# Another order of ScalarE's and VectorE's steps, and another PSUM layout of the output tiles, in a fused layer-norm, autocorrelation and octonion feed-forward kernel

## The chip, the cores and the metric

The kernel runs on one core of a Trainium2 chip. The core has a matrix engine (TensorE, PE in the profile), a vector engine (VectorE, DVE), a scalar engine (ScalarE, ACT), GpSimd (POOL) and SyncE (SP), which here only issues DMAs. Each engine works through its own program in order, and semaphores tie the programs together. The metric is the device time of the whole kernel in microseconds (us).

## The reference

x is one sequence of 2048 rows and 1024 columns, f32. The result is x plus an attention part plus a feed-forward part, both of the layer norm of x:

```python
x = L0_attn_x
xn = _layernorm(x, axis=-1)
x = x + _L0_attn_ref(xn) + _L0_ffn_ref(xn, L0_ffn_w_gate, L0_ffn_w_up, L0_ffn_w_down)

def oct_ternary_linear(xp, W):
    Wq = ternary_dequant(W)                      # sign and zero, times the mean of |W|
    M = jnp.einsum('jik,jod->koid', S_OCT, Wq)   # octonion product table, 8x8x8
    return jnp.einsum('...id,koid->...ko', xp, M)

gate = oct_ternary_linear(xp, w_gate).reshape(B, T, -1)
up = oct_ternary_linear(xp, w_up).reshape(B, T, -1)
h = jax.nn.silu(gate) * up
out = oct_ternary_linear(hp, w_down).reshape(B, T, D)
```

w_gate and w_up are 8 x 342 x 128 (hidden, input), w_down is 8 x 128 x 342. The attention part correlates each row with its own shifts, takes the six strongest, and sums the shifted rows with softmax weights. The kernel takes the unshifted row alone for it, and bounds every other shift by a small power-spectrum computation; a row that misses the bound would go to a slow branch at the end.

## The kernel before

**Tiling.** The rows come in G = 8 groups of 256 (T), each of two tiles of 128 rows (P). The 342 hidden rows come in three chunks c = 0, 1, 2, of 114, 114 and 114 rows or one fewer (CH = 114). The octonion product is done by a fast scheme: some products are made first (the first half of a unit), their four sums are mixed by eight additions on VectorE inside PSUM, and the other products are added on top (the second half). Every operand exists as a high and a low f16 part, so each product is two matmuls.

**Units.** The work is a list of units, each of which owns two PSUM banks; unit n has pair n % 4 of the four. For block g:

- G(g,c,Y) and U(g,c,Y): gate and up products of chunk c, half Y of the eight octonion parts. 16 matmuls of 256 columns in each half of the unit.
- N(g,t): the down products and output of tile t of group g. 96 matmuls of 128 columns in each half of the unit.
- X(g,0) and X(g,1): transposes of the normalised rows of group g, and their operands.
- F(g): the bound of the attention part. T and S units, at the start, make the ternary weights and their scale.

Block g (1 to 7) runs, for each chunk c, G(g,c,0), U(g,c,0), G(g,c,1), U(g,c,1), with others set in between. In what follows a block's units are called by their last two numbers. The order in blocks 1 to 6 is G00, U00, G01, U01, G10, N0, U10, X0, G11, U11, G20, N1, U20, X1, G21, U21, F, where N0 and N1 are of group g-1, and X0, X1 and F of group g+1. Block 0 has the weight units among its own, and block 7 has no X and F. In the timelines here block 2 begins near 205 us and block 3 near 272 us; block 1 begins near 138 us.

**Order on the engines.** Nothing is scheduled by a program: each engine walks over n, the place in the list, and does at n what is due, in the order in which its loop is written.

- TensorE (lines 343 to 424): at n the first half of unit n, then the second half of unit n-2. Before the first half it waits until the unit four places earlier has given its banks free; before the second half it waits for y_done, VectorE's eight additions.
- VectorE (lines 810 to 878): the first four additions of unit n (lines 734 to 738, they read the copy pk), then what ends unit n-2 (line 838: the product h of a U unit; lines 849 and 850: the output of an N unit), then the second four additions (lines 750 to 782). X units have lines 727 to 732, 758 to 766, 817 and 871 (the low parts of the operands). dot (line 693) is a dot product of the two halves of a normalised row, for the bound.
- ScalarE (lines 507 to 608): the copy pk out of PSUM at n (line 568, or 562 for X), silu of the G unit n-2 (lines 593 to 596), the high f16 part of h of the U unit n-3 (line 539, "high part"), the high f16 part of h's sums (line 526, "rounding", at the place that the table round_at gives), the operand sums of X (line 579, "X sums"), z = x(1+rstd) for the output (line 515, at the place in z_at), the normalising of the next group's rows in place (line 464, norm_at), row sums and variances.
- GpSimd (lines 980 to 1001): for each U unit four additions of h (lines 990, 991, 995, 996, after which hs_done is set), and the two low parts (lines 998 and 1001). Line 1001 needs the rounding of line 526. Before U00 of a block it also makes rstd (lines 964 to 977), which the normalising waits for.

The tables' rules before: normalise, with both dots, at N0, ahead of everything else there; round_at of U00 at place + 5, that is at U10; z_at of N0 at N0 + 1 (U10) and of N1 at N1 + 3 (G21). The PSUM layout of an N unit before is the natural order of the output columns: sum s (0 to 3) and half Y at column 256 s + 128 Y of the pair.

Of the kernel before, what the change touches and what calls it, by code (L numbers as in the profile page):

```python
def octonion_ffn_attention_kernel(nc, x, w_gate, w_up, w_down, dft, lag, out):
# [7 lines left out]
    P = 128  # L9
    ROWS, D = x.shape  # L10
# [87 lines left out]
    for g in range(2, G):  # L98
# [4 lines left out]
        norm_at[place["N", b - 1, 0]] = g  # L103
    dot_at[place["T", 1, 0]], dot_at[place["S", 1]] = (0, 0), (0, 1)
# [18 lines left out]
    with ctx:  # L123
# [157 lines left out]
        def _(pe):  # L281
# [40 lines left out]
            def down(n, u, which, chunks=range(NC)):  # L322

# [3 lines left out]
                for c in chunks:  # L327
# [4 lines left out]
                    for Y in range(2):  # L332
                        for i, (s, slot, form) in enumerate(table[Y]):
                            for level in range(2):
                                at = T * (s % 2) + P * Y
                                last = nc.tensor.matmul(acc[:, n % 4, s // 2, at:at + P], operand(g, c, t, form, level),  # L336
                                                        wd[0:WIDE[c], slot, c, :], start=which == 0 and c == 0 and s // 2 not in seen,
                                                        stop=c == NC - 1 and Y == 1 and i % 4 == 3 and level == 1, skip_group_check=which == 1)
                                seen.add(s // 2)
# [87 lines left out]
        def _(act):  # L427
# [79 lines left out]
            for n in range(N + 8):  # L507
                if n in norm_at and n < N and units[n][0] == "N":
                    normalise(norm_at[n], 0)
                    normalise(norm_at[n], 1)  # L510
                if n in z_at:
                    g, t = z_at[n]
                    k = NT * g + t
                    act.wait_ge(zx_in[t], 16 * (g + 1))
                    nc.scalar.activation(zx[:, t, :], zx[:, t, :], ACT.Identity, bias=nmrs[:, k:k + 1], scale=onep[:, k:k + 1]).then_inc(z_done, 1)
                if n in round_at:
# [9 lines left out]
                    nc.scalar.activation(half_of(g, c, NJ + 4 * Y, 0), by_tile(sums), ACT.Copy).then_inc(hhs_done if m < LAST else tail_high, 1)  # L526
                if 3 <= n < N + 3 and units[n - 3][0] == "U":
# [11 lines left out]
                    nc.scalar.activation(half_of(g, c, 4 * Y, 0), by_tile(h), ACT.Copy).then_inc(hhi_done, 1)  # L539
# [497 lines left out]
```

## Time and profile before

| | us |
|---|---|
| three runs | 638.42, 639.18, 639.96 |
| median | 639.18 |
| the profiled execution | 638.42 |
| its span, first to last instruction | 636.6 |
| TensorE, VectorE, GpSimd and ScalarE busy | 559.4, 540.0, 457.6 and 357.2 |

How to read it: the execution that was profiled is the fastest of the three, 0.76 us under the median, and 1.8 us of it lie outside the span. The busy times are sums over the whole span. In the view of slices each character is 15.9 us, and a digit is tenths of busy time (or of TensorE's full clock). In a timeline each row is one instruction or a run of like ones: start, length, engine, line, operation, out<-in, how many, and in brackets how long the engine sat idle before it and who released it.

### The profile page before, as it was taken

To read this page: it belongs to the slowest core of one execution; us is meant where nothing else is said; L and a number is where in the kernel's file an instruction comes from. 1 tells how busy PE (TensorE), PEld (TensorE's weight loads), DVE (VectorE), ACT (ScalarE), POOL (GpSimd) and SP (SyncE) were. 2 spreads that over 40 slices of the span, in tenths; PEclk is the share of its full clock that TensorE was granted. 3 is DMA by queue.
4 is the path that set the end of the run, shared out by engine and by line. 5 is a ranking of instruction groups with operands and counts; after the bars stand their busy time and mean duration, and the time that the engine had idled before them with its cause. 6 is when DMAs were issued, how large, how long until landed. Compare 5 with 4: busy or idle time off the path is not lost.

```text
span 636.6 us, 15791 instructions
## 1 busy us (share of the span) xinstructions
PE 559.4 (88%) x6416; PEld 506.8 (80%) x6416; DVE 540.0 (85%) x1293; ACT 357.2 (56%) x503; POOL 457.6 (72%) x356
## 2 busy tenths in 40 slices
PE   0495846938999999999999999999999999999996
PEld 0374634727998899989998999899989998899896
DVE  1998779898989988998988898989899889976864
ACT  4757364537545764586547665575467545553441
POOL 2004837465967999599977997699779986987930
PEclk9777988969999999999999999999999999999999
DMA  9420002001023001120203010300130011002021
GB/s 234 112 68 0 1 1 67 1 0 68 2 68 132 3 2 68 52 83 3 67 2 133 3 60 8 134 1 22 49 133 1 3 67 43 27 2 67 2 69 67
DMA packets 10233, 30.63 MB, mean 48 GB/s; under 512 B 912, under 2 KB 4016, under 8 KB 10160
## 3 DMA queue, kind: packets, MB, share of 16 engines
q1 hardware_dynamic: 9200, 28.22, 13.5%
q10 hardware_dynamic: 960, 1.40, 0.9%
q8 instruction: 50, 0.82, 0.6%
q14 instruction: 23, 0.19, 0.1%
HBM read 21.23 MB, written 8.39 MB: 47 GB/s over the span
## 4 chain that ended last, share of the span: by engine, by line
POOL 47%; issue 28%; DVE 9%; PE 9%; ACT 4%; DMA 1%; POOLq 0%; SPq 0%; ACTq 0%; DVEq 0%
POOL hop L1001 13%; POOL hs L995 9%; POOL hs L996 8%; POOL hs L991 8%; POOL hs L990 6%; PE acc L336 5%; PE acc L318 2%; PE acc L311 2%; DMA xr<-in_x 1%; DVE zx L671 1%; POOL r L966 1%; DVE wd L685 1%; DVE hx L838 1%; ACT junk L459 1%; DVE xop L817 1%
## 5 line engine op out<-in xcount | busy, mean ns | idle before, releaser
L336 PE MATMUL acc<-wd,hop 114*128 114x128 f16 (+1 forms) x2944 | 169.6, 219 | 0.3 <-DVE acc L756 0.2
L336 PEld LDWEIGHTS acc<-wd,hop 114*128 114x128 f16 (+1 forms) x2944 | 166.6, 98 | 1.4 <-DVE acc L756 0.8
L990 POOL TENSOR_TENSOR hs<-hx 114x512 f32<-114x512 f32 x47 | 60.1, 1279 | 94.7 <-DVE hx L838 93.9
L1001 POOL TENSOR_TENSOR hop<-hs,hop 114x1024 f16<-114x1024 f32 x46 | 98.5, 2141 | 36.6 <-ACT hop L526 36.6
L311 PE MATMUL acc<-xop,wg 128*128 128x256 f16 x768 | 98.1, 285 | 19.5 <-DVE zx L671 10.3
L318 PE MATMUL acc<-xop,wg 128*128 128x256 f16 x768 | 94.9, 278 | 16.7 <-DVE acc L774 11.5
L568 ACT ACTIVATE pk<-acc 114x512 f32<-114x512 f32 (+1 forms) x112 | 65.7, 588 | 68.5 <-PE acc L336 34.9
L311 PEld LDWEIGHTS acc<-xop,wg 128*128 128x128 f16 x768 | 77.0, 102 | 32.7 <-DVE zx L671 10.8
L318 PEld LDWEIGHTS acc<-xop,wg 128*128 128x128 f16 x768 | 75.6, 100 | 29.7 <-DVE acc L774 12.5
L998 POOL TENSOR_TENSOR hop<-hx,hop 114x1024 f16<-114x1024 f32 x46 | 99.1, 2154 | 0.0
L311 PE MATMUL acc<-xop,wu 128*128 128x256 f16 x768 | 93.6, 276 | 3.7 <-DVE xop L871 2.9
L318 PE MATMUL acc<-xop,wu 128*128 128x256 f16 x768 | 91.8, 273 | 3.9 <-DVE acc L774 2.9
L539 ACT ACTIVATE hop<-hx 114x1024 f16<-114x1024 f32 x46 | 48.6, 1056 | 73.9 <-DVE hx L838 73.9
L734 DVE TENSOR_TENSOR bd<-acc,pk 114x256 f32<-114x256 f32 (+1 forms) x112 | 47.0, 420 | 48.1 <-ACT pk L568 48.1
L311 PEld LDWEIGHTS acc<-xop,wu 128*128 128x128 f16 x768 | 75.8, 99 | 14.1 <-DVE xop L871 3.2
L318 PEld LDWEIGHTS acc<-xop,wu 128*128 128x128 f16 x768 | 73.8, 98 | 14.6 <-DVE acc L774 3.6
L526 ACT ACTIVATE hop<-hs 114x1024 f16<-114x1024 f32 x46 | 48.5, 1055 | 46.9 <-POOL hs L996 46.9
L838 DVE SCALAR_TENSOR_TENSOR hx<-hx,few,acc 114x1024 f32<-114x1024 f32 x47 | 59.8, 1272 | 6.4 <-PE acc L318 3.3
L995 POOL TENSOR_TENSOR hs<-hs 114x512 f32<-114x512 f32 x47 | 62.4, 1328 | 3.7
L996 POOL TENSOR_TENSOR hs<-hs 114x512 f32<-114x512 f32 x47 | 62.4, 1328 | 0.0
L991 POOL TENSOR_TENSOR hs<-hx 114x512 f32<-114x512 f32 x47 | 60.0, 1277 | 0.0
L738 DVE TENSOR_TENSOR acc<-acc,pk 114x256 f32<-114x256 f32 (+1 forms) x112 | 47.3, 422 | 0.0
(133 smaller groups left out, 824.3 us busy)
## 6 DMA issues: line engine op xcount, KB each, us to landing
xr<-in_x SPq DMA_DIRECT2D x16, 512.0 KB, 4.8
zx<-in_x SPq DMA_DIRECT2D x16, 512.0 KB, 3.7
out_y<-zx SPq DMA_DIRECT2D x16, 512.0 KB, 2.9
hop<-in_w_down SPq DMA_DIRECT2D x1, 1364.0 KB, 18.1
hop<-in_w_gate ACTq DMA_DIRECT2D x1, 1152.0 KB
hop<-in_w_up SPq DMA_DIRECT2D x1, 1152.0 KB
hop<-in_w_gate ACTq DMA_DIRECT2D x1, 192.0 KB
hop<-in_w_up SPq DMA_DIRECT2D x1, 192.0 KB
```

Of the source, the lines that this page charges most:

```text
L311: last = nc.tensor.matmul(acc[:, n % 4, s // 2, T * (s % 2):T * (s % 2 + 1)], wm[:, c, slot, :], xop[:, g % 2, form, level, :], start=s // ...
L318: last = nc.tensor.matmul(acc[:, n % 4, s // 2, T * (s % 2):T * (s % 2 + 1)], wm[:, c, slot, :], xop[:, g % 2, form, level, :], start=Fals ...
L336: last = nc.tensor.matmul(acc[:, n % 4, s // 2, at:at + P], operand(g, c, t, form, level), wd[0:WIDE[c], slot, c, :], start=which == 0 and ...
L539: nc.scalar.activation(half_of(g, c, 4 * Y, 0), by_tile(h), ACT.Copy).then_inc(hhi_done, 1)
L568: nc.scalar.activation(pk[0:rows, q % 2, :, :], pair[0:rows, :, T:2 * T], ACT.Copy).then_inc(copied, 1)
L838: nc.vector.scalar_tensor_tensor(hx[0:CH, m % 4, :, :], hx[0:CH, m % 4, :, :], (hsc, nhsc)[v[3]][0:CH, :], bank_pair(n - 2, CH).rearrange( ...
L990: nc.gpsimd.tensor_tensor(hs[:, 4:8:2, :], h[:, 0:4:2, :], h[:, 1:4:2, :], ALU.add)
L991: nc.gpsimd.tensor_tensor(hs[:, 5:8:2, :], h[:, 0:4:2, :], h[:, 1:4:2, :], ALU.subtract).then_inc(hpair_done, 1)
L995: nc.gpsimd.tensor_tensor(hs[:, 0:2, :], hs[:, 4:6, :], hs[:, 6:8, :], ALU.add).then_inc(hs_done, 1)
L996: nc.gpsimd.tensor_tensor(hs[:, 2:4, :], hs[:, 4:6, :], hs[:, 6:8, :], ALU.subtract).then_inc(hs_done, 1)
L998: nc.gpsimd.tensor_tensor(half_of(g, c, 4 * Y, 1), by_tile(h), half_of(g, c, 4 * Y, 0), ALU.subtract).then_inc(h_free, 1)
L1001: nc.gpsimd.tensor_tensor(half_of(g, c, NJ + 4 * Y, 1), by_tile(hs[:, 0:4, :]), half_of(g, c, NJ + 4 * Y, 0), ALU.subtract).then_inc(h_rea ...
```

## The change

It has five parts.

1. **Layout of N units.** The sum s of half Y stands at bank Y, columns 128 s. Every addition, and the copy pk, of an N unit then reads and writes two runs of 128 columns, one in each bank, and the output of an N unit takes three instructions (512, 384 and 128 columns) and not two (896 and 128).
2. **Normalise and dots.** ScalarE's normalising stays at N0 but stands at the end of what is done there. The two dots go from N0 to the end of X0 and the end of X1 on VectorE.
3. **Rounding of U00.** It stands one place earlier, at N0 and ahead of the copy pk there.
4. **z.** It stands behind the rounding at the same place, and z of N0 moves from U10 to G11. z of N(7,0) moves to an earlier place in the tail.
5. **X sums.** At the place after an X unit they stand ahead of the copy pk of that place, and not behind it.

```diff
@@ tables @@
+        dot_at[place["X", g, 0]], dot_at[place["X", g, 1]] = (g, 0), (g, 1)
...
-        late = 6 if g == 0 or c == 2 else 4 if (c, Y, g) == (1, 0, G - 1) else 5
+        late = 6 if g == 0 or c == 2 else 4 if (c, Y) == (0, 0) or (c, Y, g) == (1, 0, G - 1) else 5
...
-        z_at[place["N", g, t] + (t if g == G - 1 else 1 if t == 0 else 2 if g == G - 2 else 3)] = (g, t)
+        z_at[place["N", g, t] + (3 if (g, t) < (G - 2, 1) else 2 if g == G - 2 else 1) if (g, t) != (G - 1, 0) else place["-", 2]] = (g, t)
@@ down, TensorE @@
-                                at = T * (s % 2) + P * Y
-                                last = nc.tensor.matmul(acc[:, n % 4, s // 2, at:at + P], operand(g, c, t, form, level),
+                                last = nc.tensor.matmul(acc[:, n % 4, Y, P * s:P * (s + 1)], operand(g, c, t, form, level),
@@ ScalarE @@
-                if n in norm_at and n < N and units[n][0] == "N":
-                    normalise(norm_at[n], 0)
-                    normalise(norm_at[n], 1)
-                if n in z_at:
...
                 if n in round_at:
...
+                if n in z_at:
...
+                if 1 <= n <= N and units[n - 1][0] == "X":
+                    u = units[n - 1]
+                    act.wait_ge(y_done, 4 * quad_no[u] + 4)
+                    nc.scalar.activation(xop[:, u[1] % 2, NJ + 4 * u[2]:NJ + 4 * u[2] + 4, 0, :],
...
-                if n in norm_at and n < N and units[n][0] != "N":
+                if n in norm_at:
                     normalise(norm_at[n], 0)
                     normalise(norm_at[n], 1)
@@ VectorE @@
-                if n in norm_at and kind == "N":
-                    dot(norm_at[n], 0)
-                    dot(norm_at[n], 1)
...
-                        nc.vector.scalar_tensor_tensor(res[:, 0:most], pair[:, 0:most], osc[:, :], res[:, 0:most], ALU.mult, ALU.add)
-                        nc.vector.scalar_tensor_tensor(res[:, most:D], pair[:, most:D], nosc[:, :], res[:, most:D], ALU.mult, ALU.add).then_inc(out_done, 1)
+                        nc.vector.scalar_tensor_tensor(res[:, 0, :, :], pair[:, 0, :, :], osc[:, :], res[:, 0, :, :], ALU.mult, ALU.add)
+                        nc.vector.scalar_tensor_tensor(res[:, 1, 0:3, :], pair[:, 1, 0:3, :], osc[:, :], res[:, 1, 0:3, :], ALU.mult, ALU.add)
+                        nc.vector.scalar_tensor_tensor(res[:, 1, 3, :], pair[:, 1, 3, :], nosc[:, :], res[:, 1, 3, :], ALU.mult, ALU.add).then_inc(out_done, 1)
```

The first place is ScalarE from silu of G01 to the copy of G11, in a block from 1 to 6. hop<-hs is the rounding, xr<-xr the normalising, pk<-acc 128x512 the copy of N0 (and, with xop<-acc behind it, of X0), hop<-hx the high part of h, zx<-zx is z. Before:

```order
L596 ACTIVATE hx<-acc,few 114x1024
L464 ACTIVATE xr<-xr,nmrs,rs 128x1024 x2
L568 ACTIVATE pk<-acc 128x512
L515 ACTIVATE zx<-zx,nmrs,onep 128x1024
L526 ACTIVATE hop<-hs 114x2x4x128
L539 ACTIVATE hop<-hx 114x2x4x128
L568 ACTIVATE pk<-acc 114x512
L593 ACTIVATE hx<-acc,few 114x768
L594 ACTIVATE hx<-acc,few 114x256
L562 ACTIVATE pk<-acc 128x512
L563 ACTIVATE xop<-acc 128x4x256
L526 ACTIVATE hop<-hs 114x2x4x128
```

After, to the end of the same stretch (the copy of G11 is the last row):

```order
L595 ACTIVATE hx<-acc,few 114x1024
L517 ACTIVATE hop<-hs 114x2x4x128
L569 ACTIVATE pk<-acc 128x512
L463 ACTIVATE xr<-xr,nmrs,rs 128x1024 x2
L535 ACTIVATE hop<-hx 114x2x4x128
L572 ACTIVATE pk<-acc 114x512
...
L517 ACTIVATE hop<-hs 114x2x4x128
L522 ACTIVATE zx<-zx,nmrs,onep 128x1024
L539 ACTIVATE xop<-acc 128x4x256
L572 ACTIVATE pk<-acc 114x512
```

The rounding of U00 moved from the fifth row to the second, ahead of the copy of N0, and the normalising and z moved behind it.

The second place is ScalarE at the start of the program, over X(0,0) and X(0,1). The row with hx,few<-hop 114x3072 is the sum of |w_up|. Before:

```order
L562 ACTIVATE pk<-acc 128x512
L563 ACTIVATE xop<-acc 128x4x256
L562 ACTIVATE pk<-acc 128x512
L563 ACTIVATE xop<-acc 128x4x256
L579 ACTIVATE xop<-acc 128x4x256
L474 ACTIVATE hx,few<-hop 114x3072
L579 ACTIVATE xop<-acc 128x4x256
```

After:

```order
L563 ACTIVATE pk<-acc 128x512
L564 ACTIVATE xop<-acc 128x4x256
L539 ACTIVATE xop<-acc 128x4x256
L563 ACTIVATE pk<-acc 128x512
L564 ACTIVATE xop<-acc 128x4x256
L539 ACTIVATE xop<-acc 128x4x256
L473 ACTIVATE hx,few<-hop 114x3072
```

The X sums of X(0,0) moved ahead of the copy and the high part of X(0,1), and those of X(0,1) ahead of the sum of |w_up|.

The third place is VectorE from the last additions of X0 to the product h of U10 in the place of G11; dj,dots<-xr is a dot. After the change:

```order
L770 TENSOR_TENSOR acc<-acc,bd 128x256
L849 SCALAR_TENSOR_TENSOR zx<-acc,few,zx 128x4x128
L850 SCALAR_TENSOR_TENSOR zx<-acc,few,zx 128x3x128
L851 SCALAR_TENSOR_TENSOR zx<-acc,few,zx 128x128
L692 SCALAR_TENSOR_TENSOR dj,dots<-xr 128x512
L738 TENSOR_TENSOR bd<-acc,pk 114x256
L739 TENSOR_TENSOR acc<-acc,pk 114x256
L740 TENSOR_TENSOR bd<-acc,pk 114x256
L742 TENSOR_TENSOR acc<-acc,pk 114x256
L839 SCALAR_TENSOR_TENSOR hx<-hx,few,acc 114x1024
```

Before, the output stood there in two rows, and no dot stood between it and the additions of G11.

## Rows read from the trace of the kernel before

**Rows 1.** The page: busy time of each engine, and the clock in 40 slices.

```profile
PE 559.4 (88%) x6416; PEld 506.8 (80%) x6416; DVE 540.0 (85%) x1293; ACT 357.2 (56%) x503; POOL 457.6 (72%) x356
...
PEclk9777988969999999999999999999999999999999
```

**Rows 2.** Timeline of TensorE in blocks 2 and 3, with columns as told above.

```profile
233.13 1.04 PE L378 MATMUL acc<-ident,xr 128*128 128x128 f32 x8
234.01 5.53 PE L336 MATMUL acc<-wd,hop 114*128 114x128 f16 x96
...
246.44 1.91 PE L318 MATMUL acc<-xop,wg 128*128 128x256 f16 x16
...
271.67 1.92 PE L318 MATMUL acc<-xop,wg 128*128 128x256 f16 x16 [0.73 <-DVE acc L782]
...
339.00 1.92 PE L318 MATMUL acc<-xop,wg 128*128 128x256 f16 x16 [0.73 <-DVE acc L782]
```

**Rows 3.** Timeline of ScalarE in block 2, over N0 and U10.

```profile
225.25 2.37 ACT L464 ACTIVATE xr<-xr,nmrs,rs 128x1024 f32<-128x1024 f32 x2 [0.99 <-POOL onep L977]
228.15 0.60 ACT L568 ACTIVATE pk<-acc 128x512 f32<-128x512 f32 x1 [0.53 <-PE acc L336]
...
231.19 1.06 ACT L526 ACTIVATE hop<-hs 114x1024 f16<-114x1024 f32 x1 [1.31 <-POOL hs L996]
```

**Rows 4.** Timeline of GpSimd in block 2.

```profile
227.76 1.72 POOL L995 TENSOR_TENSOR hs<-hs 114x512 f32<-114x512 f32 x1
229.44 1.72 POOL L996 TENSOR_TENSOR hs<-hs 114x512 f32<-114x512 f32 x1
...
270.35 1.27 POOL L990 TENSOR_TENSOR hs<-hx 114x512 f32<-114x512 f32 x1 [3.93 <-DVE hx L838]
```

**Rows 5.** Timeline of VectorE in block 2.

```profile
227.66 0.69 DVE L693 SCALAR_TENSOR_TENSOR dj<-xr 128x512 f16<-128x512 f32 x1 [1.62 <-ACT xr L464]
...
228.46 1.57 DVE L693 SCALAR_TENSOR_TENSOR dj<-xr 128x512 f16<-128x512 f32 x1
...
229.96 0.41 DVE L734 TENSOR_TENSOR bd<-acc,pk 128x256 f32<-128x256 f32 x1
...
242.01 0.42 DVE L734 TENSOR_TENSOR bd<-acc,pk 114x256 f32<-114x256 f32 x1
...
267.67 0.42 DVE L734 TENSOR_TENSOR bd<-acc,pk 114x256 f32<-114x256 f32 x1 [0.45 <-ACT pk L568]
```

**Rows 6.** Groups of instructions by line: busy us, mean ns, idle before.

```profile
L838 DVE SCALAR_TENSOR_TENSOR hx<-hx,few,acc 114x1024 f32<-114x1024 f32 x47 | 59.8, 1272 | 6.4 <-PE acc L318 3.3 <-ACT hx L596 3.1
...
L849 DVE SCALAR_TENSOR_TENSOR zx<-acc,few,zx 128x896 f32<-128x896 f32 x16 | 18.3, 1144 | 8.3 <-PE acc L336 8.3
```

**Rows 7.** Timelines of block 1: GpSimd's last sum of U00, ScalarE's copy of N0.

```profile
158.37 1.28 POOL L996 TENSOR_TENSOR hs<-hs 114x512 f32<-114x512 f32 x1
...
160.24 0.60 ACT L568 ACTIVATE pk<-acc 128x512 f32<-128x512 f32 x1 [0.94 <-PE acc L336]
```

**Rows 8.** Timelines of the start: ScalarE, then TensorE.

```profile
26.43 1.02 ACT L579 ACTIVATE xop<-acc 128x1024 f16<-128x1024 f32 x1 [2.55 <-DVE acc L766]
27.35 2.76 ACT L474 ACTIVATE hx<-hop 114x3072 f16<-114x3072 f32 x1
...
30.54 1.02 ACT L579 ACTIVATE xop<-acc 128x1024 f16<-128x1024 f32 x1 [0.35 <-DVE acc L766]
...
30.34 0.56 PE L406 MATMUL acc<-few,ones 128*128 128x2 f32 x2 [7.83 <-ACT hx L474]
32.97 6.55 PE L311 MATMUL acc<-xop,wg 128*128 128x256 f16 x32 [2.07 <-DVE xop L871]
```

**Rows 9.** Timelines of block 0 at G20: ScalarE, then TensorE.

```profile
105.27 0.58 ACT L568 ACTIVATE pk<-acc 114x512 f32<-114x512 f32 x1
106.08 1.02 ACT L579 ACTIVATE xop<-acc 128x1024 f16<-128x1024 f32 x1 [0.24 <-DVE acc L766]
...
108.75 1.92 PE L318 MATMUL acc<-xop,wg 128*128 128x256 f16 x16 [3.03 <-DVE acc L774]
```

More of the change, by code:

```diff
@@ L334, in down @@
                             for level in range(2):
-                                at = T * (s % 2) + P * Y
-                                last = nc.tensor.matmul(acc[:, n % 4, s // 2, at:at + P], operand(g, c, t, form, level),
-                                                        wd[0:WIDE[c], slot, c, :], start=which == 0 and c == 0 and s // 2 not in seen,
-                                                        stop=c == NC - 1 and Y == 1 and i % 4 == 3 and level == 1, skip_group_check=which == 1)
-                                seen.add(s // 2)
+                                last = nc.tensor.matmul(acc[:, n % 4, Y, P * s:P * (s + 1)], operand(g, c, t, form, level),
+                                                        wd[0:WIDE[c], slot, c, :], start=which == 0 and c == 0 and Y not in seen,
+                                                        stop=c == NC - 1 and i == 7 and level == 1, skip_group_check=which == 1)
+                                seen.add(Y)
                 if NC - 1 in chunks:
@@ L566, in _ @@
                             act.wait_ge(spec_mm, prod_no[u] + 1)
-                            rows = P if kind == "N" else CH
-                            nc.scalar.activation(pk[0:rows, q % 2, :, :], pair[0:rows, :, T:2 * T], ACT.Copy).then_inc(copied, 1)
+                            if kind == "N":
+                                nc.scalar.activation(pk[:, q % 2, :, :].rearrange("p y (i t) -> p y i t", t=P),
+                                                     pair.rearrange("p y (s t) -> p y s t", t=P)[:, :, 1::2, :], ACT.Copy).then_inc(copied, 1)
+                            else:
+                                nc.scalar.activation(pk[0:CH, q % 2, :, :], pair[0:CH, :, T:2 * T], ACT.Copy).then_inc(copied, 1)
                     if kind == "F":
@@ L575, in _ @@
                         absolute(2)
-                if 1 <= n <= N and units[n - 1][0] == "X":
-                    u = units[n - 1]
-                    act.wait_ge(y_done, 4 * quad_no[u] + 4)
-                    nc.scalar.activation(xop[:, u[1] % 2, NJ + 4 * u[2]:NJ + 4 * u[2] + 4, 0, :],
-                                         bank_pair(n - 1).rearrange("p b (i t) -> p (b i) t", t=T), ACT.Copy).then_inc(xhs_done, 1)
                 if 2 <= n < N + 2 and units[n - 2][0] == "G":
@@ L711, in quad_parts @@
                 rows = pair.shape[0]
-                four = [pair[:, i // 2, T * (i % 2):T * (i % 2 + 1)] for i in range(4)]
-                odd = [pk[0:rows, q % 2, i, :] for i in range(2)]
-                room = [bd[0:rows, q % 2, i, :] for i in range(2)]
+                if kind == "N":
+                    four = [pair[:, :, P * i:P * (i + 1)] for i in range(4)]
+                    odd = [pk[:, q % 2, :, P * i:P * (i + 1)] for i in range(2)]
+                    room = [bd[:, q % 2, :, P * i:P * (i + 1)] for i in range(2)]
+                else:
+                    four = [pair[:, i // 2, T * (i % 2):T * (i % 2 + 1)] for i in range(4)]
+                    odd = [pk[0:rows, q % 2, i, :] for i in range(2)]
+                    room = [bd[0:rows, q % 2, i, :] for i in range(2)]
                 return four, odd, room
```

14 lines of the change are left out of this document (7 added, 7 removed).

## The prediction

> **What bounds the kernel now.** I read the busy times and the clock first. TensorE is busy for 559.4 of 636.6 us, more than any other engine, and its clock is at full (2.4 GHz) in every slice from the eleventh on, while the start shows 7 and 8 tenths of it [rows 1]. So there are two regimes: a start of about 155 us, where TensorE waits often and the clock falls, and blocks 1 to 7, where it hardly waits. Then I read the timelines of one block, engine by engine. In block 2 the second half of N0 starts at 234.01, and that of G11 at 246.44, neither with a wait in brackets; the one wait that shows is 0.73 us before the second half of G21, for VectorE's additions [rows 2]. The next question is how much room the work ahead of each of these points has. ScalarE copies N0 at 228.15, as soon as TensorE has made it, and rounds the sums of U00 only at 231.19, when GpSimd releases it [rows 3]: GpSimd's last sum runs from 229.44 to 231.16 [rows 4]. VectorE begins its additions of N0 at 229.96, behind the two dots [rows 5]. From such a first addition to TensorE's start of a second half, with a product h in between, it takes 4.0 us: 267.67 [rows 5] to 271.67 [rows 2]. From 229.96 that gives 233.96, and TensorE starts at 234.01. So N0 has no room at all, though no wait is shown there. That is the place to look at.
>
> **The rounding ahead of the copy of N0, blocks 2 to 6.** ScalarE works in order. After the change it waits at the rounding until GpSimd has the sums of U00, with the copy of N0, the normalising and the high part of U01 queued behind it. VectorE waits for the copy, TensorE for VectorE. When are the sums ready? The two sums run beside the dots and take 1.72 us each [rows 4]; in block 1 the like one takes 1.28 [rows 7]. The dots leave this place, so the sums end 2 x 0.44 = 0.88 earlier, at 230.3. The rounding is 1.06 long [rows 3], and the next instruction starts about 0.1 before its end: copy at 231.3, done (0.60) at 231.9. VectorE's additions start there and not at 229.96, 1.9 late, and 4.0 later, at 235.9, TensorE can start the second half of N0: **+1.9** against 234.01. The normalising (2.37 for both rows [rows 3]) ends near 234.2, about 1.1 after TensorE reaches the transposes of X0 at 233.13 [rows 2]; these take 0.9 (to 234.01), so they are done before 235.9 and the wait for N0 is the last one. VectorE's two dots, which I took off this place, lie in its idle time now.
>
> **The dot and the three-part output ahead of G11.** From 229.96 VectorE runs on without a wait until the additions of G11 at 242.01 [rows 5], so these shift by 1.9. Right ahead of them stands the output of N0, and between the two now a dot. Alone a dot is 0.69 long [rows 5], about 0.6 net of the overlap with the next. The output's extra instruction: 896 columns take 1144 ns [rows 6] and 256 take 0.42 [rows 5], so a column costs 1.13 ns and an instruction 0.13; +0.13. The additions of G11 start at 242.01 + 1.94 + 0.6 + 0.13 = 244.7. Behind the first four additions comes the product h of U10, 1.27 long [rows 6]; an addition is (4.0 - 1.27) / 8 = 0.34, so h is done 4 x 0.34 + 1.27 = 2.6 after the first addition. Only then are U10's banks free for G20, whose first half stands ahead of the second half of G11. Before that was 242.01 + 2.6 = 244.6, and the second half of G11 started at 246.44, 1.8 later [rows 2]; now it is 247.3 and 249.1, so **+2.7** in all at this point. z at its new place stands behind the rounding of U01 and ends some 0.6 before the output wants it; I take 0 for it, and if that room is gone it costs what is missing. The X sums at G11 start when the additions of X0 are done and end about 1 before VectorE can take the copy: 0.
>
> **The dot ahead of G21.** The additions of G21 wait 0.45 for their copy at 267.67 [rows 5]. The dot and the extra instruction are 0.73, so they start 0.3 later, and TensorE, which already waits there [rows 2], starts 0.3 later: **+0.3**. GpSimd is idle for 3.93 before 270.35 [rows 4], so this dot runs alone. The X sums now stand ahead of that copy; they end just as TensorE has made G21, so 0 (0.1 at most).
>
> Together 3.0 a block. The rows repeat 67.3 us apart (271.67 and 339.00 [rows 2]) in blocks 2 to 6, so 5 x 3.0 = **+15.0**.
>
> **Block 1** is otherwise: the sums of U00 end at 159.65, before the copy's 160.24 [rows 7], so the copy is 0.4 late, while VectorE is rid of two dots (2.3 in block 2 [rows 5]) ahead of it. N0 gains what TensorE waited there, between 0 and 0.6; with the +0.3 at G21 I take **-0.3**. Block 7 has no normalising, no rstd on GpSimd and no X; its sums are ready in time: 0. In the tail, z of N(7,0) goes ahead of a rounding and delays GpSimd's last low part by 1.1 us, with about as much room before TensorE needs it: 0. The last output has one more instruction: **+0.1**.
>
> **The start.** The X sums of X(0,0) wait for VectorE until 26.43 [rows 8]. The copy and the high part of X(0,1), now queued behind, begin at 27.35 (where the sum of |w_up| followed the X sums before) and take about 1.5 (0.6 and 1.0, a little overlapped), so VectorE starts X(0,1) at 28.9 and not at 26.3, 2.6 late. The X sums of X(0,1) go from 30.54 to 33.1, and the sum of |w_up| behind them from 27.35 to 34.1; with 2.76 and the read of its accumulator it ends at 37.0. TensorE's matmul for the total moves from 30.34 to 37.1, and G(0,0,0) behind it from 32.97 to 37.5: **+4.5** at this point. ScalarE and VectorE get the up threshold 4.3 later; what follows is a chain of the three with no DMA in it that could cover: I take **+4.4**, with 2.6 and 6.7 as the ends. At G20 of block 0 the copy goes from 105.27 to behind the X sums of 106.08, to 107.0; VectorE's additions are 1.7 late, and TensorE waits for them already (3.03) [rows 9]: **+1.7**.
>
> **The layout of N.** TensorE issues the same matmuls, four in a row into the same 128 columns: 0. Nothing in the trace shows an addition over two runs of 128 columns. It has as many elements, so it can't be cheaper; at worst it costs a second fixed share, 0.13 for each of eight, 1.0 an N unit. The output of 896 columns crosses both banks with no step in its price [rows 6], which is the nearest row, so I take 0.
>
> **Sum.** 4.4 + 1.7 - 0.3 + 15.0 + 0.1 = 20.9, on the profiled execution 638.42 + 20.9 = 659.3; that execution is 0.76 under the median, so **660.0** for a median.
>
> **A rule beside it.** In rows 4 and 5 the second dot takes 1.57 where the first takes 0.69, while GpSimd's two sums take 1.72 each. The Trainium skill, "SBUF — State Buffer", section "Who interferes with whom", says that a VectorE instruction with two inputs in SBUF contends with a GpSimd instruction that reads SBUF. The trace agrees; the rule speaks for taking the dots from that place, and against any new place beside GpSimd's work, which is the second rival below.
>
> **Rivals.**
> - *The clock falls in the blocks.* TensorE gets gaps of 1.4, 0.5 and 0.9 in each of blocks 2 to 6. At the start, after 7.83 and 2.07 of waiting, 32 matmuls took 6.55 [rows 8]; after a gap of 3.03, 16 took 1.92, which is full speed [rows 9]. So a fall costs up to 6.55 - 3.6 = 3 us, and gaps of this size did not bring one there. With one in each block: 5 x 1.5 to 3, so 667 to 675. The Trainium skill, "TensorE: Matmul & The Clock Gate", Part 1, says that the array falls to half its clock when it idles; by it, this rival depends on how long the new gaps are.
> - *The dot ahead of G11 meets GpSimd.* GpSimd's low parts of U01 end about where it starts. If it meets them, it costs 1.57 and not 0.69, +0.9 a block: 664.5. The dot at G21 can't (3.93 idle).
> - *GpSimd is in time.* If in blocks 2 to 6 the sums of U00 are ready by 228.15, as in block 1, the 1.9 goes and most of the 0.8 behind it stays hidden: 5 x 0.3 to 1.1 and the start, 645 to 650. It would need sums 2 us sooner than 230.3, and I see only the 0.88.
> - *GpSimd, not TensorE, sets the pace,* which ends on the other side. Then each block becomes shorter by the 0.88 of its sums, -4.4, and the first 4.4 of the start are covered, since GpSimd has no sums to make yet; only 1.7 stays: 638.42 - 2.7, so 636.5 for a median. It decides where GpSimd has no idle time in a block; its 3.93 [rows 4], against a TensorE that is busy throughout, speaks against it.
>
> **How the numbers follow.** Forecast 0.75, clock 0.07, dot beside GpSimd 0.08, GpSimd in time 0.06, GpSimd's pace 0.04. The forecast's own bounds: the start 2.6 to 6.7, the layout up to 1.0, so 2.5 to 4.0 a block, though not all at once. That makes 653 to 668, which holds the dot's rival too and leaves out GpSimd in time, its pace, and most of the clock, below 0.2 in all. A difference of 0.2% (1.3 us) is about what a measurement of this kernel can tell from none: slower 0.95, within it 0.02, faster 0.03.
>
> **What would show it.** The rounding of U00 starting near 0.9 earlier in its block, with a wait of some 6 us for GpSimd ahead of it, and the copy of N0 right behind it; TensorE's second half of N0 with a wait for VectorE's additions; a block period of 70.3 us where it is 67.3; GpSimd's sums all at 1.28; the matmul for the total of |w_up| at 37 us. Wrong would be: a copy of N0 that still starts when TensorE has made it, a period under 69, additions of N units clearly above 0.42, or a clock digit under 9 in the blocks.

## The result, and the profile after

| | before | after | difference |
|---|---|---|---|
| median | 638.82 | 659.12 | ratio 1.0315, 95% interval 1.029 to 1.0338 |
| the profiled execution | 638.42 | 658.81 | +20.39 |
| its span | 636.6 | 657.0 | +20.4 |

The page of the changed kernel, busy times and clock, which answer to [rows 1]:

```profile
PE 560.9 (85%) x6416; PEld 505.5 (77%) x6416; DVE 534.7 (81%) x1309; ACT 358.4 (55%) x503; POOL 452.7 (69%) x356
...
PEclk9778988879999999999999999999999999999999
```

TensorE is busy for 560.9 us where it was 559.4, VectorE and GpSimd a little less, and the clock digits of the blocks are all 9. So nearly all of the 20 us is idle time of TensorE, and the blocks show where. TensorE's timeline of block 2 (start, length, engine, line, operation, in brackets the idle time before it and who ended it), for [rows 2]:

```profile
210.83 1.92 PE L319 MATMUL acc<-xop,wg 128*128 128x256 f16 x16 [0.73 <-DVE acc L786]
...
241.01 1.09 PE L377 MATMUL acc<-ident,xr 128*128 128x128 f32 x8 [1.21 <-DVE hx L839]
242.35 5.54 PE L335 MATMUL acc<-wd,hop 114*128 114x128 f16 x96 [0.25 <-DVE acc L760]
...
253.71 1.92 PE L312 MATMUL acc<-xop,wg 128*128 128x256 f16 x16 [0.59 <-DVE hx L839]
255.47 1.91 PE L319 MATMUL acc<-xop,wg 128*128 128x256 f16 x16
...
280.89 1.92 PE L319 MATMUL acc<-xop,wg 128*128 128x256 f16 x16 [0.73 <-DVE acc L786]
```

Block 2 begins 6.50 late (210.83 for 204.33). N0's second half is 8.34 later than before (242.35 for 234.01), so 1.84 of that arose in the block. G11's is 9.03 later: 2.53 in all. The last row is 9.22 later: 2.72 in all, and the block lasts 70.06 where it lasted 67.33. The same waits stand in blocks 3 to 6.

ScalarE in block 2, for [rows 3]: the rounding, the copy of N0, the normalising, then the rounding of U01 and z.

```profile
236.78 1.06 ACT L517 ACTIVATE hop<-hs 114x1024 f16<-114x1024 f32 x1 [6.02 <-POOL hs L997]
237.74 0.58 ACT L569 ACTIVATE pk<-acc 128x512 f32<-128x512 f32 x1
238.22 2.36 ACT L463 ACTIVATE xr<-xr,nmrs,rs 128x1024 f32<-128x1024 f32 x2
...
246.16 1.06 ACT L517 ACTIVATE hop<-hs 114x1024 f16<-114x1024 f32 x1 [1.06 <-POOL hs L997]
247.12 1.23 ACT L522 ACTIVATE zx<-zx,nmrs,onep 128x1024 f32<-128x1024 f32 x1
```

VectorE in block 2, for [rows 5]: the first addition of N0, and the output of N0 with the dot ahead of G11.

```profile
238.35 0.42 DVE L738 TENSOR_TENSOR bd<-acc,pk 128x256 f32<-128x256 f32 x1 [5.82 <-ACT pk L569]
...
249.01 0.74 DVE L849 SCALAR_TENSOR_TENSOR zx<-acc,few,zx 128x512 f32<-128x512 f32 x1
249.67 0.60 DVE L850 SCALAR_TENSOR_TENSOR zx<-acc,few,zx 128x384 f32<-128x384 f32 x1
250.19 0.34 DVE L851 SCALAR_TENSOR_TENSOR zx<-acc,few,zx 128x128 f32<-128x128 f32 x1
250.45 0.68 DVE L692 SCALAR_TENSOR_TENSOR dj<-xr 128x512 f16<-128x512 f32 x1
```

GpSimd in block 2, for [rows 4]: the last sum of U00 and the last low part of U01.

```profile
235.48 1.26 POOL L997 TENSOR_TENSOR hs<-hs 114x512 f32<-114x512 f32 x1
...
248.18 2.13 POOL L1002 TENSOR_TENSOR hop<-hs,hop 114x1024 f16<-114x1024 f32 x1
```

ScalarE sits 6.02 us at the rounding until GpSimd has the sums (at 236.74), with the copy of N0 behind it. VectorE waits 5.82 for that copy. The dot starts 0.14 after GpSimd's low part has ended (248.18 + 2.13 = 250.31) and takes 0.68.

The start, for [rows 8]: ScalarE, then TensorE.

```profile
33.50 1.02 ACT L539 ACTIVATE xop<-acc 128x1024 f16<-128x1024 f32 x1 [4.28 <-DVE acc L770]
34.42 2.75 ACT L473 ACTIVATE hx<-hop 114x3072 f16<-114x3072 f32 x1
...
37.41 0.56 PE L405 MATMUL acc<-few,ones 128*128 128x2 f32 x2 [15.15 <-ACT hx L473]
37.83 5.50 PE L312 MATMUL acc<-xop,wg 128*128 128x256 f16 x32
...
115.09 3.60 PE L319 MATMUL acc<-xop,wg 128*128 128x256 f16 x16 [6.33 <-DVE acc L778]
```

Split at the same instructions of both traces: +6.90 to the second half of G(1,0,0) (147.88 for 140.98), -0.40 in block 1 from there, 5 x 2.73 = +13.64 in blocks 2 to 6, +0.26 behind. Together 20.4.

### The profile page after: what moved, and what is told of

Its sections match the earlier page's. It is cut to its first block, busy times and chain, and to the rows that moved or that the text cites. A ratio compares the mean times of both kernels' runs of the same rounds, so it can differ in the third digit from the quotient of the medians.

```text
span 657.0 us, 15807 instructions
## 1 busy us (share of the span) xinstructions
PE 560.9 (85%) x6416; PEld 505.5 (77%) x6416; DVE 534.7 (81%) x1309; ACT 358.4 (55%) x503; POOL 452.7 (69%) x356
## 4 chain that ended last, share of the span: by engine, by line
POOL 46%; issue 29%; PE 9%; DVE 9%; ACT 4%; DMA 2%; ACTq 0%; POOLq 0%; DVEq 0%
POOL hop L1002 13%; POOL hs L996 8%; POOL hs L992 8%; POOL hs L997 8%; POOL hs L991 7%; PE acc L335 5%; PE acc L319 3%; DMA hop<-in_w_gate 2%; DVE zx L670 1%; PE acc L312 1%; DVE wd L684 1%; POOL r L967 1%; DVE hx L839 1%; DVE xop L821 1%; ACT hx L473 0%
## 5 line engine op out<-in xcount | busy, mean ns | idle before, releaser
L839 DVE SCALAR_TENSOR_TENSOR hx<-hx,few,acc 114x1024 f32<-114x1024 f32 x47 | 59.7, 1270 | 6.4 <-PE acc L319 3.3
L572 ACT ACTIVATE pk<-acc 114x512 f32<-114x512 f32 x96 | 56.2, 587 | 14.2 <-PE acc L312 11.6
L996 POOL TENSOR_TENSOR hs<-hs 114x512 f32<-114x512 f32 x47 | 60.2, 1280 | 3.7
L997 POOL TENSOR_TENSOR hs<-hs 114x512 f32<-114x512 f32 x47 | 60.1, 1280 | 0.0
```

What stands on the lines that cost most here:

```text
L572: nc.scalar.activation(pk[0:CH, q % 2, :, :], pair[0:CH, :, T:2 * T], ACT.Copy).then_inc(copied, 1)
L839: nc.vector.scalar_tensor_tensor(hx[0:CH, m % 4, :, :], hx[0:CH, m % 4, :, :], (hsc, nhsc)[v[3]][0:CH, :], bank_pair(n - 2, CH).rearrange( ...
L996: nc.gpsimd.tensor_tensor(hs[:, 0:2, :], hs[:, 4:6, :], hs[:, 6:8, :], ALU.add).then_inc(hs_done, 1)
L997: nc.gpsimd.tensor_tensor(hs[:, 2:4, :], hs[:, 4:6, :], hs[:, 6:8, :], ALU.subtract).then_inc(hs_done, 1)
```

## The experiments

Each ran beside the kernel before on the same chip; the kernel before came out at 638.88 to 639.24 there, and at 638.82 beside the changed kernel. "Period" is the time between the second halves of G21 of two blocks from 2 to 6 (67.33 before, 70.06 after). Kernels whose start is the same reach G(1,0,0) at up to 1.7 us from each other (140.98 before, 142.71 with the layout alone), so the period is the finer measure of the block.

### The start: the X sums

```diff
-(after) X sums of the X unit at n - 1, then the copy pk of n
+        the copy pk of n, then the X sums
```

> The changed kernel with the X sums behind the copy of their place again, all else as changed. My theory: the start's +4.3 and the delay at G20 of block 0 go, and nothing changes in blocks 1 to 7. The traces show G(0,0,0)'s second half 4.3 late and the end of block 0 6.9 late; so 659.1 - 6.9 = 652.2, of which 2.6 belong to G20. If G20 is only the 1.7 of the forecast and the rest is something else (TensorE's clock, which was low there), 653.1. Rival: VectorE and TensorE had cover at the start and the X sums cost nothing in the end: 658 or more. The matmul of the total of |w_up| is back near 30.3, block period unchanged at 70.1.

Measured: 653.55, 5.6 less than the changed kernel's 659.12; the second half of G(1,0,0) is at 142.62 for 147.88, 5.3 earlier though its first weights landed 0.33 later; period 70.03. The X sums cost 5.6, a little less than the two first terms of the sum gave, 4.4 + 1.7, and they have no part in the block.

### The layout alone

```diff
-(before) at = T * (s % 2) + P * Y; acc[:, n % 4, s // 2, at:at + P]
+         acc[:, n % 4, Y, P * s:P * (s + 1)], with copy, additions and output to match
```

> The kernel before with the new PSUM layout of the N units alone: copy and additions over two runs of 128 columns, output in three instructions. My theory: an addition over two runs costs what one over 256 columns costs (the changed kernel shows 0.42 for both), so only the last output is longer: 638.8 + 0.1 = 638.9. Rival: a second fixed share of 0.13 for each of the eight additions, which stands on the path at N0 in every block: +1.0 a block and more, 645 or above.

Measured: ratio 1.0009 (0.9999 to 1.0018), 639.95, period 67.34. An addition over two runs of 128 columns, one in each bank, costs no more than one over 256 columns. VectorE's rows for the first addition in the changed kernel, from 205 to 480 us, with busy time and mean ns behind the bar:

```profile
L738 DVE TENSOR_TENSOR bd<-acc,pk 114x256 f32<-114x256 f32 x48 | 20.0, 417 | 8.0 <-ACT pk L572 8.0
...
L738 DVE TENSOR_TENSOR bd<-acc,pk 128x256 f32<-128x256 f32 x8 | 3.4, 424 | 31.5 <-ACT pk L569 31.5
```

The second row is the form of the N units (two runs), the first that of G and U units (one run).

### The rounding put back, by itself

```diff
-(after) late = ... 4 if (c, Y) == (0, 0) or (c, Y, g) == (1, 0, G - 1) else 5
+        late = ... 4 if (c, Y, g) == (1, 0, G - 1) else 5
```

> The changed kernel with one thing undone: the rounding of U00 stands at U10 again (place + 5), all else as changed. My theory: the wait of ScalarE for GpSimd at the rounding is the cause of +1.84 at N0, and the dot and the three-part output cost something ahead of G11 only because VectorE's additions of N0 start late; with the copy of N0 on time VectorE starts them about 1.1 us sooner than in the kernel before (no dots there), so the 0.7 behind is covered. Then 2.5 a block goes in blocks 2 to 6: 659.1 - 12.6 = 646.5, and the block period is 67.5. Rival: the dot ahead of G11 has a price of its own, whatever the rounding does: only 5 x 1.84 goes, 649.9, period 68.2. Second rival: the wait comes from the normalising behind the copy, not from the rounding: then at most 1 us goes, 658.

Measured: 659.54, no gain at all. My theory (646.5) fell here, and so did the first rival (649.9). The second comes near in time (658), but not by its reason: the normalising still stands behind the copy, and TensorE has no wait at X0 and N0 any more, so the early rounding did make that wait. The time is lost again 10 us later, where TensorE now waits 1.46 ahead of G20. Block 2 of this kernel begins at 214.26, 3.4 later than in the changed kernel. Here are ScalarE's rounding of U01 and z, then VectorE's output of N0 and the dot:

```profile
249.44 1.06 ACT L517 ACTIVATE hop<-hs 114x1024 f16<-114x1024 f32 x1 [3.51 <-POOL hs L997]
250.41 1.23 ACT L522 ACTIVATE zx<-zx,nmrs,onep 128x1024 f32<-128x1024 f32 x1
...
251.75 0.75 DVE L849 SCALAR_TENSOR_TENSOR zx<-acc,few,zx 128x512 f32<-128x512 f32 x1 [1.87 <-ACT zx L522]
...
253.20 0.94 DVE L692 SCALAR_TENSOR_TENSOR dj<-xr 128x512 f16<-128x512 f32 x1
```

VectorE waits 1.87 for z, which stands behind the rounding of U01, and that one waits 3.51 for GpSimd. The sums of U01 keep their time: this rounding starts 35.2 after the block's beginning here and 35.3 in the changed kernel. So the change has more than one delay in the block, side by side, and the early rounding hides the other: while it makes VectorE late, z is in time (it ended at 248.35, the output began at 249.01). The period becomes 69.63, not 67.5, and block 1, which the early rounding hardly delays, loses 3.5 more.

### The early rounding alone, on the kernel before

```diff
-(before) late = ... 4 if (c, Y, g) == (1, 0, G - 1) else 5
+         late = ... 4 if (c, Y) == (0, 0) or (c, Y, g) == (1, 0, G - 1) else 5
```

> The kernel before with one thing done: the rounding of U00 at N0 (place + 4) and so ahead of the copy of N0; normalising, both dots and z stay where they were. The run with the rounding put back late in the changed kernel came out the same as the changed kernel, because there z stands behind the rounding of U01 and the output of N0 waits for it (1.87). So the question is whether the early rounding costs something by itself. My theory: yes. The sums of U00 end at 231.16 (with the dots beside them), the rounding ends near 232.2, VectorE's additions of N0 start 2.9 later than at 229.96, nothing in the block gives it back: period 70.2, and 638.9 + 5 x 2.9 = 653.4. Rival: the early rounding costs nothing, the new place of z and the dots cost it all: 639 to 640, period 67.4.

Measured: ratio 1.0353 (1.0336 to 1.0371), 661.87. The early rounding by itself costs more than the whole change. TensorE in block 2, which begins at 206.95:

```profile
238.04 1.56 PE L378 MATMUL acc<-ident,xr 128*128 128x128 f32 x8 [2.11 <-DVE hx L838]
239.39 6.74 PE L336 MATMUL acc<-wd,hop 114*128 114x128 f16 x96
...
253.02 1.91 PE L318 MATMUL acc<-xop,wg 128*128 128x256 f16 x16
```

N0's second half is 2.76 late by its place in the block (239.39 - 2.62 against 234.01), as expected (2.9) with the dots still beside GpSimd's sums. What I had not expected: the 96 matmuls take 6.74 for 5.53, and 6.90 to 7.07 in the later blocks. After a gap of 2.11 TensorE worked at half its clock (1.2 for 2.4 GHz) for part of the time, +1.2 here and up to 1.6 in later blocks. In blocks 2 and 3 the transposes behind the gap are slow already (1.56 and 1.22 for 1.04); in blocks 4 to 6 they take 1.09, and the clock falls behind them. Periods are 71.3 to 71.7, and block 1 loses 2.1. The page's clock row of this kernel:

```profile
PEclk9887967968999989998999989998999999999999
```

That is the first rival's mechanism. In the changed kernel the gap at the same place is 1.21 and the clock stays at full.

### z alone, and z with the rounding

The first edit is in the changed kernel; the second adds the late rounding to it.

```diff
-(after) z_at[place["N", g, t] + (3 if (g, t) < (G - 2, 1) ...
+        z_at[place["N", g, t] + (1 if t == 0 and g < G - 1 else 3 if (g, t) < (G - 2, 1) ...
```

> The changed kernel with z of N0 back at U10 (the rounding of U00 stays early). z then stands between the normalising (ends near 240.6 in block 2) and the high part of U01 (240.99). My theory: z at its new place, G11, costs nothing in the changed kernel (it ends at 248.35 and the output starts at 249.01), so putting it back brings nothing, and at U10 it pushes the high part and the copy of U10 by 0.8 with no room but 0.3 of VectorE's: 659.1 + 5 x 0.8 = 663, between 659.1 and 664. Rival: z at G11 is on the path and its return gains: 655 or below.

Measured: 662.75, period 70.64, and G20 waits 1.19 for 0.59. As expected: at U10 z is in the way. That it costs nothing at G11 while the rounding is early is what the changed kernel's output of N0 shows, which starts without a wait.

> The changed kernel with two things undone together: the rounding of U00 at U10 again, and z of N0 at U10 again. Theory: there are two causes side by side in the block, the rounding ahead of the copy of N0 and, hidden behind it, z behind the rounding of U01; only without both does the time go. Then the block period is that of the kernel before with the dots moved (67.43), perhaps 0.1 more by the three-part output: 5 x (70.06 - 67.5) = 12.8 less, block 1 gives 0.6 back: 646.9. Rival: dots and normalising at their new places cost it whatever rounding and z do: 657 or above, period 69.6 or more.

Measured: 663.9, far from the 646.9 and on the rival's side (657 or above). The theory of two causes fell too: there is a third. VectorE of this kernel in block 2 (begins at 213.05), at the first addition of U10 and the dot ahead of G11, then GpSimd's low part beside that dot:

```profile
243.27 0.42 DVE L738 TENSOR_TENSOR bd<-acc,pk 114x256 f32<-114x256 f32 x1 [1.82 <-ACT pk L572]
...
251.14 1.78 DVE L692 SCALAR_TENSOR_TENSOR dj<-xr 128x512 f16<-128x512 f32 x1
...
250.24 2.13 POOL L1002 TENSOR_TENSOR hop<-hs,hop 114x1024 f16<-114x1024 f32 x1
```

The copy of U10 is late (1.82), since the normalising (2.36) now stands behind the copy of N0, with rounding, z and high part queued after it. That brings VectorE to the dot while GpSimd's low part runs, and the dot takes 1.78 where it took 0.68. TensorE then waits 2.00 at G20, and in three of the five blocks its clock falls there too (16 matmuls in 3.27, 2.90 and 2.54 for 1.92; period 71.3 in these and 69.63 in the others). TensorE at G20 of block 3:

```profile
325.13 3.27 PE L312 MATMUL acc<-xop,wg 128*128 128x256 f16 x16 [2.00 <-DVE hx L839]
```

### All of ScalarE's order back

```diff
 (after, with the late rounding and z of N0 at U10)
+                if n in norm_at and n < N and units[n][0] == "N":
+                    normalise(norm_at[n], 0)
+                    normalise(norm_at[n], 1)
...
+                if n in z_at:
...
                 if n in round_at:
...
-                if n in z_at:
...
-                if n in norm_at:
+                if n in norm_at and n < N and units[n][0] != "N":
```

> The changed kernel with all of ScalarE's order at N0 and U10 as before: normalising ahead of the copy of N0, z of N0 and then the rounding of U00 at U10. What is left of the change is the layout, the dots and the X sums. Theory: then all of the 2.7 a block goes but what the dots cost alone (0.1) and the one more output instruction (0.1): period 67.5, and the start keeps its 5.6: 638.9 + 5.6 + 5 x 0.2 + 0.6 = 646.1. Rival: the changes at the X sums or the layout have a part in the block: period 68.5 or more, 651 or more.

Measured: 647.5, period 67.58. The second halves of G21 of blocks 2 and 3 in this kernel:

```profile
279.92 1.92 PE L319 MATMUL acc<-xop,wg 128*128 128x256 f16 x16 [0.72 <-DVE acc L789]
...
347.50 1.92 PE L319 MATMUL acc<-xop,wg 128*128 128x256 f16 x16 [0.72 <-DVE acc L789]
```

With rounding, z and normalising in their old order together, 2.48 of the 2.73 a block go. What stays is the start and 0.25 a block for the dots and the third output instruction. So the block's loss is ScalarE's order at N0 and U10 as a whole. Putting back the rounding, z, or both does not give it back; the normalising alone was not put back.

### The dots alone, with the normalising, and both at X1

```diff
 (before)
+        dot_at[place["X", g, 0]], dot_at[place["X", g, 1]] = (g, 0), (g, 1)
...
-                if n in norm_at and kind == "N":
-                    dot(norm_at[n], 0)
-                    dot(norm_at[n], 1)
```

> The kernel before with the two dots alone moved, from N0 to the ends of X0 and X1 on VectorE. My theory: VectorE is not what TensorE waits for at N0 in blocks 2 to 6, so the room gained there (its additions start some 1.1 sooner, GpSimd's sums take 1.28 and not 1.72) brings no time; the dot ahead of G11 is covered by this room; the dot ahead of G21 costs 0.2 in each of blocks 1 to 6, and block 1 gains up to 0.6: 638.8 + 0.8 = 639.6, between 638.8 and 640.3. Rival: the contention of dots and GpSimd was on the path, its 0.88 goes in each of five blocks: 634.5. Second rival: the dot ahead of G11 costs its 0.6 in full: 642.6.

Measured: ratio 1.002 (1.0009 to 1.0032), 640.88; period 67.42. GpSimd's sums of U00 fall from 1.72 to 1.27, and no time comes of it: TensorE did not wait for them. Block 1 gained nothing, against my expectation: its N0 no longer waits, but G20 then waits 0.61 for the product h. The dots' move costs 0.1 a block, 0.2 in block 1, and the rest is the start's.

```diff
 (the same, and)
-                if n in norm_at and n < N and units[n][0] == "N":      (ahead of the copy)
-                    normalise(norm_at[n], 0)
-                    normalise(norm_at[n], 1)
...
-                if n in norm_at and n < N and units[n][0] != "N":      (at the end)
+                if n in norm_at:
```

> The kernel before with the dots moved (as in the run with the dots alone) and the normalising at the end of N0's place, behind the copy; the rounding stays at U10, z too. With rounding and z both put back the changed kernel kept a period of 69.63, and its trace shows two things: VectorE's additions of U10 wait 1.82 for a copy that is queued behind normalising, rounding, z and high part, and then the dot ahead of G11 takes 1.78 beside a low part of GpSimd, where it takes 0.68 in the changed kernel. Theory: this is the normalising behind the copy: U10's additions start 1.6 later than with the dots alone, the dot falls fully into GpSimd's low part, and G20 waits for the product h of U10: period 69.4, so 638.9 + 2.0 from 5 blocks each + 1.5 = 650.4. Rival: the place of the normalising is free and something else of the change (three-part output, X sums, z behind the rounding) made the 69.63: 641, period 67.4.

Measured: ratio 1.0076 (1.0057 to 1.0095), 643.71, period 68.29: the normalising behind the copy costs 0.87 a block over the dots alone, not 2, and the time lies between the theory's 650.4 and the rival's 641. The copy of U10 is as late as I said (VectorE waits 1.83 for it), but the dot is not slow. VectorE's dot and GpSimd's low parts of U00 and U01 in this kernel:

```profile
243.23 0.68 DVE L691 SCALAR_TENSOR_TENSOR dj<-xr 128x512 f16<-128x512 f32 x1
...
234.09 2.14 POOL L996 TENSOR_TENSOR hop<-hs,hop 114x1024 f16<-114x1024 f32 x1 [0.80 <-ACT hop L524]
...
241.22 2.13 POOL L993 TENSOR_TENSOR hop<-hx,hop 114x1024 f16<-114x1024 f32 x1
243.32 2.58 POOL L996 TENSOR_TENSOR hop<-hs,hop 114x1024 f16<-114x1024 f32 x1
```

Normalising and z both stand ahead of the rounding of U00 here, and make GpSimd wait 0.80 for it; all of GpSimd's work behind is that much later. So the dot starts 0.09 before the low part of U01's sums and keeps its speed, and it is GpSimd that takes 2.58 for 2.13.

```diff
-(after) dot_at[place["X", g, 0]], dot_at[place["X", g, 1]] = (g, 0), (g, 1)
+        both dots of g at the end of X(g,1)
```

> The changed kernel with both dots at the end of X1 (the one at the end of X0 moved there). Theory: the dot ahead of G11 is on the path in the changed kernel: without it G20's first half no longer waits (0.59), and the second half of G11 starts 0.6 sooner; a second dot ahead of G21 costs its full 0.7 there, since the first has used the idle time of VectorE: period 70.1 again, 659.3 in all, with the wait ahead of G21 at 0.7 to 1.4. Rival: the dot ahead of G21 stays covered: period 69.5, 656. Second rival: the dot ahead of G11 cost nothing and the second at G21 does: period 70.7, 662.

Measured: 662.58, period 70.46. G20's wait fell from 0.59 to 0.21, so the dot ahead of G11 was on the path for 0.38 and not for 0.6; a second dot at X1 costs 0.8 there, where TensorE now waits 0.89 at F as well. The answer lies near the second rival's: the dots stand better one at each X unit.

### A version faster than both

The kernel before has a place that none of the change's parts touches. VectorE at the end of block 0, the weight steps of T(2,1), and GpSimd beside them:

```profile
130.31 1.49 DVE L678 TENSOR_TENSOR zx<-zx 114x512 f16<-114x512 f16 x1
131.83 6.43 DVE L685 TENSOR_TENSOR wd<-zx 114x512 f16<-114x512 f16 x4
...
130.07 1.45 POOL L990 TENSOR_TENSOR hs<-hx 114x512 f32<-114x512 f32 x1
131.48 1.45 POOL L991 TENSOR_TENSOR hs<-hx 114x512 f32<-114x512 f32 x1
133.00 1.32 POOL L995 TENSOR_TENSOR hs<-hs 114x512 f32<-114x512 f32 x1
134.28 1.44 POOL L996 TENSOR_TENSOR hs<-hs 114x512 f32<-114x512 f32 x1
135.69 2.30 POOL L998 TENSOR_TENSOR hop<-hx,hop 114x1024 f16<-114x1024 f32 x1
...
140.98 3.60 PE L318 MATMUL acc<-xop,wg 128*128 128x256 f16 x16 [8.42 <-DVE acc L774]
```

The first two are VectorE's, then GpSimd's sums and first low part of U(0,2,1), then TensorE behind. Four f16 additions that take 1.43 for T(2,0) take 6.43 here. Instruction by instruction, GpSimd's end at 132.92, 134.32, 135.72 and 137.98, and the four additions at 133.20, 134.60, 136.00 and 138.26, each 0.28 behind one of GpSimd's. So one addition gets through for each GpSimd instruction, and the last one waits for a low part of 2.30.

```diff
 (before, GpSimd)
+                if (g, c, Y) == (0, 2, 1):
+                    pool.wait_ge(slots_done, 9)
...
-        late = 6 if g == 0 or c == 2 else ...
+        late = 7 if (g, c, Y) == (0, 2, 1) else 6 if g == 0 or c == 2 else ...
```

> The kernel before with GpSimd held off VectorE's weight steps at the end of block 0. In the kernel before the four f16 additions of T(2,1) into wd take 6.43 from 131.83, beside GpSimd's sums of U(0,2,1), where those of T(2,0) and T(2,2) take 1.43; the step ahead of them takes 1.49 and not 0.42; TensorE waits 8.42 for VectorE right behind (140.98). Here GpSimd starts these sums only when the weight steps are done, and their rounding on ScalarE stands one place later, so that no copy queues behind it. Theory: the contention costs 6 us on the path and GpSimd's idle time of 8.13 behind takes up the delay: 638.9 - 6 = 633, with the four additions at 1.43. Rival: GpSimd comes late into block 1 and gives it back at N0 or at U00: 637 to 639. Second rival: the four additions are slow for another reason than GpSimd: 6.43 again and 639 or more.

Measured: ratio 0.9937 (0.9921 to 0.9954), 635.23, 4.0 less than the 639.24 beside it, where 6 were expected. The four additions take 1.43, so the second rival is out. The missing part is the familiar one: the rounding of U(0,2,1) waits 3.05 for GpSimd ahead of the copy of G01, which VectorE wants 2.97 earlier. One place later (`late = 8`):

> The run with GpSimd held at the end of block 0, with the rounding of U(0,2,1) one place later still, at U01 of block 1 (place + 8). That run gained 4.0 of the 6 expected: its rounding waits 3.05 for GpSimd at 144.38, ahead of the copy of G01, and VectorE waits 2.97 for this copy. Theory: with the rounding behind that copy up to 2.3 more is gained: 633, between 632.5 and 634.5. Rival: GpSimd then waits for the rounding, and the sums of U00 in block 1 become late: 635.2 or more.

Measured: ratio 0.9902 (0.9885 to 0.9918), 632.41 against 639.24. VectorE, GpSimd and ScalarE of this kernel at the same place:

```profile
131.16 1.43 DVE L685 TENSOR_TENSOR wd<-zx 114x512 f16<-114x512 f16 x4
...
138.98 1.26 POOL L992 TENSOR_TENSOR hs<-hx 114x512 f32<-114x512 f32 x1 [8.47 <-DVE wd L685]
...
140.93 0.58 ACT L568 ACTIVATE pk<-acc 114x512 f32<-114x512 f32 x1
...
144.08 1.06 ACT L526 ACTIVATE hop<-hs 114x1024 f16<-114x1024 f32 x1 [0.29 <-POOL hs L998]
```

GpSimd's 8.13 of idle time lay behind its sums; now it lies ahead of them (8.47), and block 2 begins at 197.45 for 204.33. So 0.6% was to be had by holding an engine back (with the rounding one place later), and 1.0% with the rounding two places later, out of the way of the next copy.

## Why the prediction was right, and where it was not

- **The rounding ahead of the copy of N0 (+1.9).** By its place in the block the rounding starts at 230.28, the copy at 231.24, VectorE's additions at 231.85, for 230.3, 231.3 and 231.9; N0's second half came 1.84 late. Right as a reading of the chain. It is not what one would gain by undoing it: put back alone it brings nothing, since z becomes late instead and the dot meets GpSimd (0.94 for 0.68), and done alone it costs 2.76 and the clock.
- **The transposes of X0.** This step missed. I had the normalising as what they wait for, ending 1.1 late; they came 1.38 late (234.51 by their place), released by the product h of U01 (L839), which stands between VectorE's late additions of N0 and whose banks X0 takes. It cost nothing only because N0's second half waited longer still; I should have asked for the banks as I did at G20.
- **The dot and three-part output ahead of G11 (+2.7 in all).** +2.53. The term was mis-sized by 0.1: the dot's share on the path is 0.38, by the run with both dots at X1. z had 0.66 of room there (it ends at 248.35, the output starts at 249.01), as I had put it at 0.6.
- **G21 (+0.3).** +0.19; the additions start at once, without their 0.45 of waiting.
- **Five blocks (+15.0).** +13.64: the three terms a little too large, each time.
- **Block 1 (-0.3).** -0.40.
- **The start (+4.4, and +1.7 at G20).** The second half of G20 of block 0 is 6.34 late, of which 4.64 were there before that place: +1.70 for G20. Of the 4.64, 0.36 is the first weight DMA, which landed later in that execution; +4.28 for the X sums. The total's matmul is at 37.41. Not in my sum: 16 matmuls at half clock there (3.60 for 1.92). At G(1,0,0) the delay is 6.90, of which the run with the X sums put back gives them 5.6. The rest is the 0.36 and some 0.9 that no run separates; kernels with the same start differ there by up to 1.7.
- **Layout (0).** 0, by a run of its own.
- **The sum.** 20.9 forecast, 20.4 measured on the profiled executions: an excess of 1.4 in the blocks and 0.1 in block 1 against 0.8 missing at the start and 0.2 in the tail. The total is nearer than its terms because their errors cancel, and that part is luck: the X sums themselves cost 0.5 less than forecast, and what made the start longer was not in the sum.
- **Rivals.** The clock did not fall in the blocks at gaps of 1.21 and 0.59, but it did in two of the runs, at 2.11 and 2.00. The dot ahead of G11 missed GpSimd's low part by 0.14 us; in four of the runs it met it (0.91, 0.94, 0.98 and 1.78). Both rivals deserved more than 0.07 and 0.08. GpSimd was not in time (ScalarE waited 6.02 for it), and did not set the pace: with its sums shortened by moving the dots alone, the period stayed at 67.42.

The Trainium skill, "SBUF — State Buffer", section "Who interferes with whom", says that the issue order decides who blocks. The traces agree in two cases: the dot that began inside GpSimd's low part took 1.78 and the low part its usual 2.13; the dot that began 0.09 ahead took 0.68 and the low part 2.58.

## What to carry to other kernels

An in-order engine that is asked early for something another engine has late holds up everything queued behind it: ask of every step that is moved forward what its input waits for, and who waits for the next three instructions. When several such delays lie side by side, undoing one may show nothing, and doing one alone may cost more than all (23 us for the rounding, 20 for the whole change); group the edits by the engine whose order they share and undo the group. And look beyond the change: a group of like instructions that takes four times as long in one place as in another (6.43 and 1.43) was worth 6.8 us here, with an engine beside it held back.

## What the runs showed of the hardware

- **VectorE beside GpSimd.** An f16 addition of 512 columns, both inputs and the output in SBUF, takes 0.42 alone and four in a row beside GpSimd's sums take 6.43 for 1.43; held apart, both are at full speed. The two engines took turns, instruction by instruction, so the side with the short instructions lost nearly all: an addition of 0.42 came through once per GpSimd instruction of 1.3 to 2.3, while GpSimd's sums took 1.32 to 1.45 for 1.27.
- **Gaps and TensorE's clock.** In blocks where TensorE is otherwise busy, gaps of 1.2 (four kernels) and of 1.46 (the rounding put back) left it at 2.4 GHz in all 25 blocks; gaps of 2.0 to 2.15 were followed by 1.2 GHz for part of the next matmuls in eight of ten blocks, at 1.2 to 1.7 us each. At the start, with many gaps, the same place is at either level from one kernel to the next (16 matmuls in 1.92 or 3.60 at G20 of block 0).
- **Two runs of columns in two PSUM banks** cost VectorE 424 ns for the 417 of one run (on 114 partitions), and ScalarE's copy of N0 0.58 for 0.60 before.
